# New orders of four engines around GpSimd's rests and neighbour sums, and one rest computed by VectorE

**Profile.** One profiled execution on the slowest core, in us unless ns is written; L12 is line 12 of the kernel. 1 busy time (PEld: TensorE's weight loads), 2 busy tenths in 40 slices (PEclk: granted clock), 3 DMA queues, 4 the chain that ended last, 5 costly groups with the idle time before them and its releaser, 6 DMA issues.

```text
span 618.9 us, 9325 instructions
## 1 busy us (share of the span) xinstructions
PE 574.5 (93%) x2934; PEld 441.4 (71%) x2934; DVE 478.4 (77%) x1168; ACT 335.5 (54%) x587; POOL 323.7 (52%) x279
## 2 busy tenths in 40 slices
PE   8995869999899998999899998999899998999996
PEld 2344756788659875788659885788658886688784
DVE  7536697679966998679956999679977899667456
ACT  4233457455746577465564657456664657445431
POOL 6543291368507673368516684187625684017421
PEclk8589879999999999999899999999999999999999
DMA  5576007693597457793596557892697656122362
GB/s 170 156 247 112 2 18 228 211 191 91 128 333 158 109 104 226 252 204 81 132 316 147 126 119 178 283 199 53 172 263 193 144 119 162 27 68 69 61 127 85
DMA packets 60000, 93.84 MB, mean 152 GB/s; under 512 B 10999, under 2 KB 15607, under 8 KB 59952
## 3 DMA queue, kind: packets, MB, share of 16 engines
q0 software_dynamic: 16544, 29.90, 29.6%
q1 hardware_dynamic: 34192, 46.58, 22.6%
q10 hardware_dynamic: 9216, 16.78, 7.4%
HBM read 61.26 MB, written 31.98 MB: 151 GB/s over the span
## 4 chain that ended last, share of the span: by engine, by line
PE 50%; DVE 37%; issue 7%; ACT 5%; POOL 1%; DMA 1%; SPq 0%; DVEq 0%; ACTq 0%; POOLq 0%
PE y L636 16%; DVE x2f L1451 9%; DVE xd L1316 6%; PE front_ps L672 6%; DVE xu L1284 6%; PE front_ps L695 5%; DVE x L1323 4%; DVE o_sb L1483 4%; PE front_ps L750 3%; PE front_ps L648 3%; DVE wtl L1418 2%; PE front_ps L680 2%; PE front_ps L686 2%; DVE stats L1467 2%; PE front_ps L636 2%
## 5 line engine op out<-in xcount | busy, mean ns | idle before, releaser
L533 POOL TENSOR_TENSOR norm<-norm 128x1 f32<-128x1 f32 x64 | 37.8, 591 | 187.2 <-DVE norm L1478 187.2
L636 PE MATMUL y<-wth,x2h 128*128 128x512 f32 x256 | 103.7, 405 | 10.6 <-DVE wtl L1418 10.6
L551 POOL TENSOR_TENSOR x2l<-x2f,x2h 128x1024 fp32r<-128x1024 f32 x32 | 81.9, 2561 | 45.6 <-ACT x2h L923 31.4
L636 PE MATMUL y<-wth,x2l 128*128 128x512 f32 x256 | 101.0, 395 | 0.0
L636 PE MATMUL y<-wtl,x2h 128*128 128x512 f32 x256 | 100.4, 392 | 0.0
L540 POOL DMA_DIRECT2D out<-o_sb x58 | 68.4, 1214 | 13.8 <-ACT o_sb L1054 10.5
L1467 DVE BATCH_NORM_STATS2 stats<-y 128x6 f32<-128x512 f32 x64 | 44.3, 692 | 39.3 <-PE y L636 39.3
L509 POOL TENSOR_TENSOR xd<-xn 128x1024 f32<-128x1024 f32 x28 | 61.7, 2206 | 24.7 <-DVE x L1323 16.6
L1451 DVE SCALAR_TENSOR_TENSOR x2f<-alb,small,front_ps 128x128 f32<-128x128 f32 x256 | 70.2, 337 | 2.2 <-POOL x2l L551 0.4
L750 PE MATMUL front_ps<-th_pt,x 128*128 128x129 f32 x512 | 68.2, 281 | 2.8 <-DVE x2f L1451 1.8
L750 PEld LDWEIGHTS front_ps<-th_pt,x 128*128 128x128 f32 x512 | 63.7, 191 | 9.3 <-DVE x2f L1451 6.2
(11 more groups left out here) (148 smaller groups left out, 1184.9 us busy)
## 6 DMA issues: line engine op xcount, KB each, us to landing
xn<-in_x SPq DMA_DIRECT2D x32, 512.0 KB, 11.3
out<-x ACTq DMA_DIRECT2D x58, 256.0 KB, 4.4
out<-o_sb POOLq DMA_DIRECT2D x58, 256.0 KB, 5.5
xu<-in_x SPq DMA_DIRECT2D x21, 512.0 KB, 11.0
xu<-in_x POOLq DMA_DIRECT2D x21, 512.0 KB, 7.6
wn<-in_L_cond_weight SPq DMA_DIRECT2D x8, 1024.0 KB, 5.4
wd<-in_L_cond_down_w SPq DMA_DIRECT2D x8, 256.0 KB, 5.3
wu<-in_L_cond_up_w SPq DMA_DIRECT2D x8, 256.0 KB, 4.1
```

Source lines behind the costliest of these rows:

```text
L551: pool.tensor_tensor(x2l[q][:, k, :], x2f[:, k % 2, :], x2h[q][:, k, :].bitcast(F32), ALU.subtract).then_inc(x2l_ready, 1)
L636: ins = mm(dst, lhs, rhs, start=first and q == 0, stop=last and q == len(parts) - 1, skip_group_check=True)
```

**Old kernel.**

| what | before |
|---|---|
| median time of 3 executions | 611.89 us (611.86 to 618.77) |
| the profiled execution: its own time, and its span | 620.66 us, 618.9 us |
| PE busy in the span | 574.5 us (93%) |
| DVE busy | 478.4 us (77%) |
| ACT busy | 335.5 us (54%) |
| POOL busy | 323.7 us (52%) |
| chain that ended last | PE 50%, DVE 37%, issue 7%, ACT 5% |

**Task.**

```python
x = x + zX*lap_x(x) + zY*lap_y(x) + zR*x*(1 - x)            # L0: neighbours in a row, in a column
x = x + softmax(mask(tanh(x @ W1 + b1) @ v)) @ x / count    # L1: attention pooling
x = x + x @ W[subject].T + b[subject]                       # L2: 512 x 512
z = relu(x @ down_w[p] + down_b[p])                         # L3: adapter, 512 -> 128 -> 512
x = x + layernorm(x + z @ up_w[p] + up_b[p]) * g[p] + b[p]
```

**Modification.** POOL keeps three of the four rests of x2; the fourth is computed by DVE in `rest_x2_last`, with a semaphore of its own. POOL's `rest_up` and `bias_rest` move from the middle of a pass for sample `n` to the end of the pass before it, where that sample is still `m`. POOL's neighbour sum of chunk 1 waits until DVE has taken chunk 0 (`around`). DVE, ACT and PE get new orders.

```diff
@@ -236,6 +236,7 @@
...
         x2l_ready = sem("x2l_ready")
+        x2l_last = sem("x2l_last")
         wn_ready = sem("wn_ready")
@@ -540,12 +541,18 @@
...

+            def left_and_right_behind(m, c):
+
+                pool.wait_ge(around, NC * (m - 1) + c)
+                left_and_right(m, c)
+
             def rest_up(n, q):
...
             def rest_x2(n, q, k):
+                assert k < KD - 1
                 pool.wait_ge(x2h_ready, KD * n + k + 1)
@@ -566,6 +573,8 @@
...
                     open_slots()
+                    rest_up(m, 1 - q)
+                    bias_rest(m, 1 - q)
                     return
@@ -583,23 +592,19 @@
...
                 if m is not None:
-                    left_and_right(m, 1)
+                    left_and_right_behind(m, 1)
                 if n is not None:
...
                     rest_x2(n, q, 1)
-                    rest_up(n, q)
-                    bias_rest(n, q)
                 if b is not None:
...
                     finish(b, 3)
-                if n is not None:
-                    rest_x2(n, q, 3)
                 if b is not None:
@@ -616,6 +621,9 @@
...
                     root(n, 0)
+                if m is not None:
+                    rest_up(m, 1 - q)
+                    bias_rest(m, 1 - q)

@@ -759,7 +767,7 @@
...
                         if h == 0:
-                            pe.wait_ge(x2l_ready, KD * n + k + 1)
+                            pe.wait_ge(*((x2l_last, n + 1) if k == KD - 1 else (x2l_ready, (KD - 1) * n + k + 1)))
                         ins = split_product(pair_a[:, half(h)], (
@@ -892,16 +900,14 @@
...
                 if m is not None:
+                    score_hidden(m, 1 - q, 0)
                     transpose_x1(m, 1 - q, 2)
-                    score_hidden(m, 1 - q, 0)
                     transpose_x1(m, 1 - q, 3)
...
                     adapter_up(n, q, 0)
+                    adapter_up(n, q, 1)
                 if m is not None:
                     score_hidden(m, 1 - q, 1)
-                if n is not None:
-                    adapter_up(n, q, 1)
-                if m is not None:
                     spread_scores(m, 0)
@@ -1131,12 +1137,11 @@
...
                     scale_rows(m, 0)
+                    centre(m, 0)
                 if b is not None:
...
                     seed(b, 5)
-                if m is not None:
-                    centre(m, 0)
                 if n is not None:
@@ -1165,8 +1170,8 @@
...
                 if m is not None:
+                    scale_rows(m, 2)
                     centre(m, 1)
-                    scale_rows(m, 2)
                 if n is not None:
@@ -1180,21 +1185,21 @@
...
                     keep_x1t(m, 1 - q, 1)
+                    centre(m, 3)
                 if b is not None:
                     scale(b, 6)
-                    scale(b, 7)
                 if n is not None:
...
                     store_base(n, 0)
-                if m is not None:
-                    centre(m, 3)
+                if b is not None:
+                    scale(b, 7)
                 if n is not None:
...
                 if m is not None:
+                    hidden(m, 0)
                     keep_x1t(m, 1 - q, 2)
-                    hidden(m, 0)
                     keep_x1t(m, 1 - q, 3)
@@ -1440,7 +1445,7 @@
...
                     wait_past(dve, x2h_ready, KD * n + k - 1)
-                    wait_past(dve, x2l_ready, KD * n + k - 1)
+                    wait_past(dve, *((x2l_last, n) if k == 1 else (x2l_ready, (KD - 1) * n + max(k - 1, 0))))
                     if k == 0:
@@ -1452,6 +1457,12 @@
...
                 ins.then_inc(x2s, 1)
+
+            def rest_x2_last(n, q):
+                dve.wait_ge(x2h_ready, KD * n + KD)
+                dve.wait_ge(x2s, KD * NG * (n + 1))
+                dve.tensor_tensor(x2l[q][:, KD - 1, :], x2f[:, (KD - 1) % 2, :],
+                                  x2h[q][:, KD - 1, :].bitcast(F32), ALU.subtract).then_inc(x2l_last, 1)

@@ -1545,6 +1556,9 @@
...
                     add_carry(n, 0, 1)
+                if m is not None:
+                    times_x(m, 0)
+                if n is not None:
                     carry_products(n, 1)
@@ -1561,8 +1575,6 @@
...
                     subtract_mean(b, 1 - q, 4)
-                if m is not None:
-                    times_x(m, 0)
                 if n is not None:
@@ -1571,39 +1583,43 @@
...
                     add_carry(n, 3, 1)
-                if m is not None:
-                    diffuse(m, 1 - q, 0)
-                    add_around(m, 1)
                 if b is not None:
...
                 if n is not None:
+                    rest_x2_last(n, q)
+                if m is not None:
+                    diffuse(m, 1 - q, 0)
+                if n is not None:
                     rest_w(n, 0)
+                if m is not None:
+                    add_around(m, 1)
+                if n is not None:
+                    rest_w(n, 1)
                 if b is not None:
...
                     diffuse(m, 1 - q, 1)
-                    add_around(m, 2)
-                if n is not None:
-                    rest_w(n, 1)
-                    rest_w(n, 2)
                 if b is not None:
...
                     subtract_mean(b, 1 - q, 7)
-                if m is not None:
+                if n is not None:
+                    rest_w(n, 2)
+                if m is not None:
+                    add_around(m, 2)
+                if n is not None:
+                    rest_z(n, 0)
+                if m is not None:
+                    add_around(m, 3)
                     times_x(m, 2)
                     diffuse(m, 1 - q, 2)
-                if n is not None:
-                    rest_z(n, 0)
-                if m is not None:
-                    add_around(m, 3)
-                if n is not None:
-                    rest_z(n, 1)
-                if m is not None:
                     times_x(m, 3)
                     diffuse(m, 1 - q, 3)
+                if n is not None:
+                    rest_z(n, 1)
+                if m is not None:
                     take_mask(m)
```

More of the change, by code:

```diff
@@ L1594, in program @@
                     subtract_mean(b, 1 - q, 7)
+                if n is not None:
+                    rest_w(n, 2)
                 if m is not None:
-                    times_x(m, 2)
-                    diffuse(m, 1 - q, 2)
+                    add_around(m, 2)
                 if n is not None:
@@ L1601, in program @@
                     add_around(m, 3)
+                    times_x(m, 2)
+                    diffuse(m, 1 - q, 2)
+                    times_x(m, 3)
+                    diffuse(m, 1 - q, 3)
                 if n is not None:
@@ L1604, in program @@
                 if m is not None:
-                    times_x(m, 3)
-                    diffuse(m, 1 - q, 3)
                     take_mask(m)
```

**Predicted.** The prediction took PE to bound the kernel, busy for 93% of the span. Its terms, 12.3 + 2.7 - 2.1 - 3.5 = 9.4 us gained, gave 602.5 us, with a range of 597 to 610.

**Effect.** The edit saved 4.4% of the run time.

The changed kernel took 590.88 us, the median of 4 executions (584.06 to 594.0), beside 615.33 us (611.86 to 620.47) of the kernel before on the same chips. The ratio is 0.9559, with a 95% interval of 0.9422 to 0.9696: faster. It is taken over the executions that no lower clock had disturbed, so it isn't the ratio of the two medians.

What follows compares the result with a forecast made beforehand.

Steps and rivals of the forecast that it cites:

- The 1.76 us wait: First linear tile of sample n: PE's wait for DVE's rest of the third weight block goes, 12.3 us over seven passes.
- a subtract more: DVE takes over one more subtract, estimated at some 1.2 us, yet arrives earlier on balance.
- give back 2.1 us: DVE's 3.43 us operation no longer runs beside POOL's rest of x2, which should return 2.1 us.
- the wait of 0.38 us for the last L0 chunk: PE's wait for the last L0 chunk, 0.38 us a pass, goes too: 2.7 us.
- the two new waits: Fourth weight block's rest about 0.3 us late (2.1 us); hidden scores to their spreading, 0.5 us a pass (3.5 us).
- the counting of seven passes: The wait of 1.76 us was counted as lost seven times, with the opening pass: 12.3 us.
- two layer-norm tiles: In DVE's order, the rest of the third weight block was said to move ahead of these two tiles.
- The forecast sum: Whole kernel: 12.3 + 2.7 - 2.1 - 3.5 = 9.4 us gained, so 602.5 us.
- The strongest way to the other side: ACT's centring and DVE's chunk 0 product delay pooled-block work: 3 us a pass, 21 us in seven, about 623 us.

**Why the prediction was wrong.**

The main cause of the outcome: before the change, TensorE waited 1.76 us in each full pass for the rest of the third block of the linear weights, because VectorE came late to it, and VectorE was late because POOL's large operations held its own for 7.1 us of a pass, 4.3 us of that right ahead of the weight rests. After the change it is held for 1.1 us, the weight rests also stand further forward in its order, and TensorE runs almost without a wait. A full pass fell from 70.12 to 66.36 us. With POOL's part of the change alone it was 67.73 us; with POOL's rests of x2 cut to an eighth and every order old, 67.66 us; with the new orders of TensorE, ScalarE and VectorE alone, 67.60 us. These parts overlap: POOL's part gives 2.4 us alone, the orders 2.5 us, both together 3.76 us.

- Right: the place and the direction. The 1.76 us wait was the largest one, and it went. Right too that VectorE would arrive earlier although it does a subtract more (1.23 us; 1.2 us was put down), and that the neighbour sum beside POOL's rest would give back 2.1 us (3.43 to 1.27 us).
- Wrong, the step that failed: the gain of a pass was put at the wait of 1.76 us and the wait of 0.38 us for the last L0 chunk, 2.14 us in all. By the starts of the matmuls, with the pace of an unbroken sequence taken off, these two places lost 1.93 and 0.60 us. Two more waits of the same list were left out (TensorE's waits before, 110 to 550 us):

```profile
PE front_ps L648 <- DVE wtl L1418: 1.2, 6, 0.2
PE front_ps L672 <- ACT x1t L923: 1.1, 6, 0.2
```

They stand before the transposes of the first L0 chunk and before the second hidden scores, they lost 0.37 and 0.35 us by the starts, and both went. The stretch to the first linear tile gave another 0.5 us, mostly in gaps before the matmuls that pool x2, which no wait in the list shows. With 0.24 us given back at the spreading of the scores this makes 3.5 of the 3.76 us; the rest lies in smaller gaps.

- Why a listed wait is shorter than what it costs: a matmul's record of 0.39 us stands over a pace of 0.23 us, and the wait is counted only from the end of the record. The page of the Trainium skill "Perfetto Trace Analysis", section "Tensor Engine Instruction (MATMUL, LD_WEIGHTS)", says that the profiler estimates the end of a matmul and doesn't observe it. The trace agrees: the transposes at 245.12 us before are listed with 0.42 us of wait, and the starts around them lose 0.60 us.
- Wrong: the two new waits, 0.3 and 0.5 us. The rest of the fourth weight block was ready at 287.63 us, before TensorE came to it at 288.28 us (0 us), and the spreading of the scores lost 0.24 us (1.72 to 1.96 us).
- Wrong: the counting of seven passes. Six are full; the opening pass had no wait for the weight rest and grew by 1.2 us.
- Wrong, but outside the sum: the rest of the third block was said to move ahead of two layer-norm tiles. In VectorE's order it passes one, and L0 work of chunk 1; the other tile stood behind it already.
- The forecast sum was 1.34 us a pass and 9.4 us in all; measured it is 3.75 us in six passes, 22.5 us. Of the 2.4 us that a pass was short, 0.4 us are the sizes of the two waits, 0.7 us the two waits left out, 0.5 us the gaps ahead of the first linear tile, 0.6 us the two new waits, and the rest the smaller gaps.
- The account of VectorE was also thinner than the trace: held time was seen at one operation and not looked for at the other three. Held time alone doesn't explain the small waits, though. With it down to 2.8 us (POOL's part alone) and 2.3 us (POOL's rests cut short), TensorE still waited 0.4 and 0.5 us for the last L0 chunk; that wait went with VectorE's new order alone. The wait before the second hidden scores went only with the new orders of TensorE and ScalarE beside it.
- The strongest way to the other side, a wait of 3 us a pass because ScalarE's centring and VectorE's product of the first L0 chunk stand ahead of the pooled blocks, did not come: the stretch to the first linear tile, in which it would have lain, fell from 34.53 to 33.68 us.

What stays open is how much of the new orders' gain is held time avoided and how much is the place of the weight rests. Moving an operation changes both, and no run parts them.

**What to carry to other kernels.**

- Where two engines can hold each other, compare the mean of an operation with its shortest; the difference times the count is time that the list of waits did not show here. It was 7.1 us in a pass of 70 us.
- An operation moved to the busier engine can pay, if that engine is the faster one at it and was being held: VectorE's 1.23 us for a rest replaced POOL's 2.4 to 2.8 us. With this one rest put back on POOL, each pass took 0.93 us longer.
- Orders of several engines are one design: TensorE's old order beside the new ones of the others cost 1.18 us a pass, with one listed wait of 0.86 us.
- Add up what a bounding engine loses from the starts of its instructions rather than from its longest listed waits. Here the two longest that were counted came to 2.14 us a pass, and 3.76 us went.
- Measure a steady pass rather than the whole time: it repeated within 0.1 us, where the executions of one kernel spread over 3 to 16 us.

**What the runs showed of the hardware that was not expected.**

Hold-ups go both ways, by who starts first. Before, VectorE's operation that started inside POOL's was held for up to 2.1 us. Where POOL's started inside VectorE's, POOL's was the one held: its neighbour sum took 2.80 us at 233.16 us against 1.88 us at 227.80 us, and VectorE's 1.28 us did not grow. An operation of VectorE with one of its two tensors in PSUM was not held (L1483, 0.74 us elsewhere), though it started inside POOL's rest of x2 and ran beside it:

```profile
277.90 2.40 POOL L551 TENSOR_TENSOR x2l<-x2f,x2h 128x1024 fp32r<-128x1024 f32 x1 [4.33 <-ACT x2h L923]
```

```profile
278.69 0.75 DVE L1483 SCALAR_TENSOR_TENSOR o_sb<-y,mv,g_row 128x512 f32<-128x512 f32 x1
```

Nor was POOL held by one: its neighbour sum took its 1.88 us from 227.80 us, beside a weight rest, with one input in PSUM, that had started at 227.74 us and took 1.21 us.

The Trainium skill, "SBUF — State Buffer", section "Who interferes with whom", states this as an exclusive lock on a shared pair of ports: a VectorE instruction with two SBUF inputs contends with a GpSimd instruction that reads SBUF, the order of issue decides which of the two blocks, and a VectorE instruction with at most one SBUF input, outside the 2-port modes, does not contend. The traces agree in each of these cases.

TensorE's granted clock fell in one of six like places. Before, each full pass has the wait of 1.76 to 1.78 us for the weight rest. Behind it, five passes kept a clock of 1.00, and in one it fell, as the windows show (stretch and length; busy us and instructions of PE, PEld, DVE, ACT, POOL; PEclk; DMA share, GB/s):

```profile
303.00:304.98 1.98, 0.22 (x1) 0.00 (x0) 1.98 (x4) 1.56 (x2) 1.71 (x1) 1.00 0.78 292
304.98:306.00 1.02, 1.02 (x3) 0.81 (x4) 1.02 (x2) 0.62 (x1) 1.02 (x1) 0.62 0.90 340
306.00:307.00 1.00, 1.00 (x4) 0.81 (x3) 0.92 (x5) 0.00 (x0) 0.46 (x2) 0.50 1.12 318
307.00:308.00 1.00, 1.00 (x5) 0.70 (x5) 1.00 (x2) 0.00 (x0) 1.00 (x2) 0.50 0.39 47
308.00:309.00 1.00, 1.00 (x8) 1.00 (x7) 0.97 (x2) 0.00 (x0) 0.00 (x1) 0.68 0.31 74
```

0.50 is the level of 1.2 GHz. That pass took 71.48 us instead of 70.1, so the fall cost 1.4 us. Why it fell in this pass and not in the others, no run shows. After, with no listed wait of the matmuls over 0.33 us in a full pass, the clock stood at 1.00 in all six.
